# Three expert tiles moved from the attention loop to the stretch after it, and three finished between the steps of the last schedule

## What was changed

`EXPERT_AT` names 13 units in place of 16, so `IN_LOOP` is 13: five expert tiles in the sixth chunk, four in the seventh, four in the eighth. The full tiles after the loop are then 13 to 20, eight in place of five. VectorE's order in the loop follows. Three of the eight, tiles 15, 16 and 17, are finished inside the last schedule, each with the copy of the turned rows of the tile three later (18, 19, 20), between its steps on VectorE; tiles 18 and 19 are finished after it. The row of unused matmuls that TensorE runs ahead of the `down` of tile 20 has 4 in place of 16.

```diff
-EXPERT_AT = ((5, (9, 11, 13, 15, 17, 19)), (6, (6, 8, 12, 14, 17)), (7, (6, 10, 12, 14, 16)))
+EXPERT_AT = ((5, (9, 11, 13, 15, 17)), (6, (6, 9, 12, 15)), (7, (6, 9, 12, 15)))
...
+            def finish_and_take(x):
+                finish_tile(x)
+                if IN_LOOP + 5 <= x + 3 < FULL:
+                    take_turned(x + 3)
+
             def schedule(counts, lo, hi):
...
                     link(dve.tensor_tensor(tiles_e[:], tiles_e[:], done_e[:], ALU.subtract))
+                if lo == FULL:
+                    finish_and_take(IN_LOOP + 2)
...
                 link(dve.tensor_tensor(started[:, 0:n, :], b3(cum_e[:], [P, n, E], 1), b3(tile_i, [P, n, E], 2),
                                        ALU.is_le))
+                if lo == FULL:
+                    finish_and_take(IN_LOOP + 3)
                 dve.tensor_reduce(tile_x, started[:, 0:n, :], AX.X, ALU.add)
                 link(dve.tensor_tensor(began[:, 0:n, :], started[:, 0:n, :], b3(tiles_e[:], [P, n, E], 1),
                                        ALU.mult))
                 link(dve.tensor_reduce(start, began[:, 0:n, :], AX.X, ALU.add))
+                if lo == FULL:
+                    finish_and_take(IN_LOOP + 4)
                 link(dve.tensor_tensor(start, tile_i, start, ALU.subtract))
...
             schedule(run[:], FULL, NT)
             dve.sem_inc(sched_ready, 1)
-            for x in range(IN_LOOP + 2, FULL - 1):
-                finish_tile(x)
-                if IN_LOOP + 5 <= x + 3 < FULL:
-                    take_turned(x + 3)
+            for x in range(IN_LOOP + 5, FULL - 1):
+                finish_and_take(x)
             take_turned(FULL)
             take_turned(FULL + 1)
             finish_tile(FULL - 1)
...
                 if x == FULL - 1:
 
-                    for _ in range(16):
+                    for _ in range(4):
                         pe.matmul(acc[:, 0:P], ident[:], ident[:], start=True, stop=True)
```

More of the change, by code:

```diff
@@ L1377, in _ @@
             loop_up(4)
-            loop_turn(5)
             loop_gate(4)
             take_block(blocks[3])
-            loop_up(5)
-            loop_gate(5)
             s, blocks = QC + 2, chunk_blocks[QC + 2]
@@ L1394, in _ @@
             ranks()
+            loop_turn(5)
+            loop_up(5)
+            loop_gate(5)
             loop_turn(6)
+            take_block(blocks[1])
             loop_up(6)
+            loop_gate(6)
             loop_turn(7)
-            loop_gate(6)
             loop_up(7)
-            take_block(blocks[1])
             loop_gate(7)
+            take_block(blocks[2])
             loop_turn(8)
             loop_up(8)
-            loop_turn(9)
             loop_gate(8)
[L1406 to L1411, removed]
             take_block(blocks[3])
@@ L1426, in _ @@
             schedule_full(EARLY_TILES, FULL)
+            loop_turn(9)
+            loop_up(9)
+            loop_gate(9)
+            loop_turn(10)
+            take_block(blocks[1])
+            loop_up(10)
+            loop_gate(10)
             loop_turn(11)
@@ L1429, in _ @@
             loop_gate(11)
-            take_block(blocks[1])
+            add_bias, residual, last_moments, turned_rows, centre_logits, offsets, row_shifts, normal_rows, logits, shares, ranks = post_parts(NCH - 1)
+            add_bias()
             loop_turn(12)
+            take_block(blocks[2])
             loop_up(12)
@@ L1434, in _ @@
             loop_gate(12)
-            loop_up(13)
             loop_turn(14)
[L1437 to L1448, removed]
+            assert IN_LOOP == 13
             take_block(BLOCKS - 1)
```

## The computation

```python
def attention(x, w_q, w_k, w_v, g_q, g_k, w_o, b_o, gamma, beta):      # x: 2 x 2048 x 128
    x_norm = layernorm(x) * gamma + beta
    q, k, v = heads(x_norm @ w_q), heads(x_norm @ w_k), heads(x @ w_v)  # 16 heads of 8
    q, k = l2_normalize(q), l2_normalize(k)
    resonance = 0.5 + 0.5 * tanh((einsum('bhqd,bhkd->bhqk', q, k) - 0.27) * 15.0)
    gate_q = 0.25 + 0.75 * sigmoid(q @ g_q)
    gate_k = 0.25 + 0.75 * sigmoid(k @ g_k)
    fused = (resonance * gate_q[..., :, None] * gate_k[..., None, :]) @ v
    return merge(fused) @ w_o + b_o

def experts(t, switch_w, switch_b, w1, b1, w2, b2):                     # 8 experts, 128 -> 512 -> 128
    prob = softmax(t @ switch_w + switch_b)
    e = argmax(prob)                                                    # one expert for each token
    return (gelu(t @ w1[e] + b1[e]) @ w2[e] + b2[e]) * max(prob)

x = x + attention(layernorm(x), ...)
x = x + experts(layernorm(x), ...)
```

## Baseline

| | before |
|---|---|
| time, median of 3 runs (lowest to highest) | 1045.47 us (1043.5 to 1046.61) |
| the profiled execution: its own time, its span | 1046.65 us, 1044.9 us |
| granted TensorE clock, mean | 0.991 |
| busy: PE, ACT, DVE, POOL | 90%, 94%, 38%, 10% |
| last sigmoid of the attention begins | 969.2 us |
| one tile after the loop on ScalarE: gelu; copies of its weights (L661, L662) | 1.15 us; 0.63 and 0.72 us |
| the same on TensorE: up; down; transpose | 1.13; 1.16; 0.27 us |
| the same on VectorE: bias (L1470), finished row (L1185), turned rows copied (L1463) | 0.29; 0.35; 0.28 us |
| ScalarE idle between the last gelu of a full tile and its next work | 988.2 to 991.0 us |
| transpose of the first rows of the last 18 tiles (L1786) | 994.34 us |
| first gelu of the last 18 tiles (L684), the last (L690) | 997.99 us, 1032.62 us |

### Its profile

One profiled execution on the slowest core, in us unless ns is written; L12 is line 12 of the kernel. 1 busy time (PEld: TensorE's weight loads), 2 busy tenths in 40 slices (PEclk: granted clock), 3 DMA queues, 4 the chain that ended last, 5 costly groups with the idle time before them and its releaser, 6 DMA issues.

```text
span 1044.9 us, 19232 instructions
## 1 busy us (share of the span) xinstructions
PE 941.4 (90%) x7645; PEld 315.3 (30%) x7645; DVE 397.1 (38%) x1242; ACT 984.9 (94%) x817; POOL 101.2 (10%) x145
## 2 busy tenths in 40 slices
PE   8899999998899988998999989899999989999985
PEld 7222222222122212221222212133222222233685
DVE  7655353532334205330434213233432233323664
ACT  2899999899999999999999999999999999999775
POOL 2000000001010000100010000201011100221333
PEclk9999999999999999999999999999999999999998
DMA  5200000000000000000200000200000000720031
GB/s 130 66 2 2 1 2 1 2 1 21 1 19 4 1 1 2 21 1 1 87 22 1 2 1 2 62 9 16 9 18 14 6 4 2 216 55 11 30 95 34
DMA packets 30938, 25.31 MB, mean 24 GB/s; under 512 B 8170, under 2 KB 28271, under 8 KB 30849
## 3 DMA queue, kind: packets, MB, share of 16 engines
q1 hardware_dynamic: 27632, 17.62, 6.3%
q0 software_dynamic: 2784, 6.33, 1.8%
q10 hardware_dynamic: 432, 0.13, 0.0%
HBM read 12.33 MB, written 12.20 MB: 23 GB/s over the span
## 4 chain that ended last, share of the span: by engine, by line
ACT 37%; PE 30%; issue 25%; DVE 6%; POOL 1%; DMA 1%; ACTq 0%; SPq 0%; DVEq 0%; POOLq 0%
ACT ring L630 35%; PE psum L1742 14%; PE psum L1724 6%; PE psum L1804 2%; PE psum L1816 1%; DVE ft L996 1%; ACT work L641 1%; PE psum L1512 1%; PE psum L1645 1%; PE psum L1698 0%; PE psum L1524 0%; PE psum L1550 0%; DMA slot_rows<-rows,slot_i 0%; DVE work L803 0%; PE psum L1558 0%
## 5 line engine op out<-in xcount | busy, mean ns | idle before, releaser
L630 ACT ACTIVATE ring<-psum 128x1536 f32<-128x1536 f32 (+1 forms) x683 | 926.7, 1615 | 13.7 <-PE psum L1724 13.5
L1742 PE MATMUL psum<-ring,vw 128*32 128x512 f32 x4096 | 547.7, 607 | 22.1 <-DVE ft L996 15.6
L1724 PE MATMUL psum<-qm,kw 32*128 32x512 f16 x2048 | 267.1, 385 | 59.0 <-ACT ring L630 58.2
L1724 PEld LDWEIGHTS psum<-qm,kw 32*128 32x128 f16 x2048 | 66.2, 91 | 513.7 <-ACT ring L630 489.7
L1742 PEld LDWEIGHTS psum<-ring,vw 128*32 128x32 f32 x4096 | 81.6, 108 | 141.4 <-issue 132.7
L996 DVE SCALAR_TENSOR_TENSOR ft<-psum,own_rows,ft 128x512 f32<-128x512 f32 x40 | 30.0, 750 | 171.5 <-PE psum L1742 171.4
L542 POOL DMA_INDIRECT slot_rows<-rows,slot_i x32 | 31.9, 997 | 627.7 <-DVE slot_i L1109 619.8
L531 POOL DMA_INDIRECT out_dram<-fo,fr x39 | 38.0, 975 | 282.1 <-DVE fo L1185 276.9
L1172 DVE COPY work<-psum 128x128 f32<-128x128 f32 x18 | 5.3, 292 | 79.5 <-PE psum L1692 79.3
L1192 DVE TENSOR_TENSOR work<-psum,work 128x512 f32<-128x512 f32 x16 | 11.1, 692 | 58.9 <-PE psum L1698 58.9
L803 DVE SCALAR_TENSOR_TENSOR work<-psum,rs,qk_beta 128x256 f32<-128x256 f32 x32 | 13.9, 479 | 46.2 <-PE psum L1512 46.2
(11 more groups left out here) (222 smaller groups left out, 654.1 us busy)
## 6 DMA issues: line engine op xcount, KB each, us to landing
slot_rows<-pad_rows SPq DMA_DIRECT2D x8, 645.0 KB, 9.2
fr<-slot_rows SPq DMA_DIRECT2D x39, 129.0 KB, 2.1
xres<-in_L_attn_x_dram SPq DMA_DIRECT2D x8, 256.0 KB, 4.5
experts<-in_L_ffn_w_dram SPq DMA_DIRECT2D x8, 256.0 KB, 3.2
kw<-in_L_ffn_w_dram SPq DMA_DIRECT2D x8, 256.0 KB, 3.9
out_dram<-fo,fr POOLq DMA_INDIRECT x39, 2.3
experts<-in_L_ffn_b_dram SPq DMA_DIRECT2D x32, 0.5 KB, 2.5
experts<-in_L_ffn_b_dram SPq DMA_DIRECT2D x8, 64.0 KB, 3.2
```

The costliest lines, as they stand in the source:

```text
L630: act.activation(ring[:, r0:r0 + n, :], psum[:, b0:b0 + n, :], ACT.Sigmoid, scale=SHARP / SPLIT ** 2, bias=-SHARP * THRESHOLD).then_inc(si ...
L1724: last = pe.matmul(psum[:, u % BUFS * UNIT + t % UNIT, :], kw[rows_j, at:at + P], qm[rows_j, s % Q_SLOTS, g, :], start=True, stop=True, ti ...
L1742: last = pe.matmul(acc[QR * j:QR * (j + 1), :], vw[:, at:at + QR], ring[:, slot_of[q * HG + j], :], start=(q in block_of), stop=(q + 1 in ...
```

## Forecast, written ahead of the run

The prediction took ScalarE to set the loop's pace and the last schedule to delay the final 18 tiles: 1045.5 - 1.8 + 3.8 = 1047.5 us. It predicted 1047.3 us, range 1043.8 to 1050.0.

## Timing with the edit

About level: a run takes 0.36% more time than it did.

The changed kernel takes 1048.32 us (median of 10 runs, 1046.11 to 1052.57) against 1044.24 us of the kernel before (10 runs, 1043.22 to 1046.61). The ratio of the means is 1.0036, with a 95% interval of 1.0021 to 1.0051: 3.8 us slower (2.2 to 5.3 us; the two medians are 4.1 us apart). The profiled execution of the changed kernel took 1047.96 us with a span of 1046.1 us. The traced pair is only 1.3 us apart: the traced execution of the kernel before (1046.65 us) was as slow as the slowest of its ten. The rest of the text therefore counts from a mark that both traces have.

The account below looks back on a forecast made before the run.

Parts of the forecast that it names:

- Step 1: In the loop, three tiles fewer at 0.6 us each take 1.8 us off, all of it on the path.
- Step 2: After the loop, the last schedule has 1.3 us of slack, and 2.8 us of finishing and copying stand inside it.
- Step 3: Inside the last schedule, VectorE also waits 2.3 us, as copies need transposes that TensorE reaches late; schedule made near 995.1 us.
- Step 4: After the loop, the fetch goes out near 995.9 us and the last 18 tiles come 3.8 us later.
- Step 5: After the loop, ScalarE alone, with three more tiles of 2.5 us, would shift the last 18 tiles by only 1.2 us.
- Step 6: Ahead of the last 18 tiles, 12 unused matmuls fewer change nothing, as TensorE waits there for the rows.
- The way to a faster kernel: Loop tiles cost 1.04 us each, VectorE does not wait in the schedule, only ScalarE's 1.2 us shift remains: 1043.6 us.
- the likeliest of its three cases, within 0.3%: Whole kernel: time within 0.3% of the kernel before, chance 0.60; faster by more had 0.12, slower by more 0.28.

## Review

### Why the prediction had the late schedule right, one wait wrong and the loss too low

**The main cause.** The kernel is 3.8 us slower (ratio 1.0036, 1.0021 to 1.0051) because finishing three tiles between the steps of the last schedule makes that schedule 4.4 us later, counted from the slots of the last chunk (11.47 us in place of 7.04), and the last 18 tiles can't be fetched without it. Their fetch comes 3.15 us later in the traces (12.27 in place of 9.12), their first gelu 2.57 us later (17.58 in place of 15.01), and they run at the same pace as before, so that none of it comes back: from the first gelu to the last 34.7 us, and 34.6 before. The loop gives back only 1.5 us. With a schedule as late as that forced on the kernel before, all tiles where they were, it took 1048.80 us, a ratio of 1.0038 (1.0024 to 1.0053), or 4.0 us. Less the loop's 1.5 us that is 2.5 of the 3.8 us. The other 1.3 us lie inside the intervals (2.2 to 5.3 us for the change) and are not explained.

**Finishing them elsewhere does not save it.** With the three tiles finished behind the schedule, the schedule was as early as before the change and the time was still 1048.84 us, a ratio of 1.0034: in its trace TensorE then waited 3.15 us for rows that VectorE copies, ScalarE 2.87 us for a weight buffer that a finished tile frees. That trace is of the slowest execution (1054.76 us), so it shows which waits take the schedule's place and not what they cost in a usual one. And with only about as much more work on ScalarE as three tiles bring (6.8 us), the kernel before took 1047.04 us, a ratio of 1.0023. The stretch between the last chunk's slots and the first rows of the last 18 tiles has idle time on every engine, but in none of these runs did the three tiles fit in it on all of them at once.

**Step 1, three tiles fewer take 1.8 us off the loop, and all of it is on the path.** Right, and hardly too large: the loop went from 944.9 to 943.4 us, 1.5 us or 0.5 us a tile. The last 212 steps, which hold all the tiles, went from 294.6 us (in all four traces with 16 tiles) to 293.0 (in three of the four with 13). The forecast's 0.6 us a tile came from 6.5 us over about eleven tiles; the row that it read has ten, which gives 0.65. What a tile costs there is about ScalarE's own sigmoid (0.63 us at its shortest).

**Step 2, the schedule has 1.3 us of slack, and work of 2.8 us stands inside it.** Right. The rows of the last chunk had been the last link before the fetch, with `sched_ready` 1.3 us ahead of them; in the changed kernel the schedule is the last link. The work inside came to 2.4 us, since instructions in a row overlap a little.

**Step 3, VectorE waits 2.3 us inside the schedule, all of it for transposes.** The sum of the waits was near (1.85 us), but most of what was waited for was something else. The transposes cost 0.65 and 0.16 us. The largest wait, 1.04 us, was for the scatter of tile 13: tile 17 is written to the same of four buffers, and that scatter stands on GpSimd behind the four of the last chunk's rows. In the loop nobody had waited for it. The prediction never looked at the buffers that a finished tile needs, which change hands later when fewer tiles are done in the loop. With six buffers in place of four the kernel took 1046.80 us, a ratio of 1.0016 (1.0005 to 1.0028); the scatter's wait was gone and the transposes cost 1.2 us in place of 0.8, so 0.4 us of the scatter's wait had hidden one for a transpose. The Trainium skill ("DMA: Bandwidth & Descriptors", the section on the anatomy of one DMA) gives a DMA a fixed cost of about 2.0 us, most of it the confirmation that it has landed; the chain of waits agrees, with 2.29 us from the start of that scatter to its landing.

**Step 4, the fetch 3.8 us later, the last 18 tiles with it.** Right in kind; its size is not settled. In the traced pair the fetch came 3.15 us later and the last gelu 2.66 us, less than forecast. The runs say more: the whole change cost 3.8 us where the forecast had 2.0 (3.8 less 1.8), so that behind the loop some 5.3 us were lost, and the late schedule forced alone cost 4.0 us where the last gelu of its trace came 2.98 us later. One reason for the gap lies in the trace of the kernel before. It is of an execution of 1046.65 us, where the median is 1044.24, and TensorE's granted clock was 0.57 and 0.58 in the 4 us after 996 us, with 5.89 us from the fetch to the first gelu, against 5.31 in the changed kernel at full clock. Of 33 more runs of that kernel the 19 with a mean granted clock of 0.993 or more took 1042.6 to 1045.2 us, and the 14 with 0.992 or less 1045.6 to 1049.2; the traced one, with 0.991, is of the slower kind. The low clock is not the whole reason: with 4 unused matmuls in place of 16 the same kernel ran at 0.989 to 0.993 and took 1045.04 us. Nor was it shown that the rows of the last chunk landed late in that trace. The fetch went out 9.12 us after the slots there, and 8.01, 8.88 and 9.10 in the three other traces in which that landing came last; in the one with 8.01 the last gelu came only 0.44 us sooner.

**Step 5, ScalarE's three more tiles alone would shift the last 18 by only 1.2 us.** Probably too low: about that load forced alone cost 2.4 us (ratio 1.0023, 1.0013 to 1.0034), and 1.5 us at the last gelu of its trace. The gaps that the forecast named do not give its figure (three tiles of 2.5 us in 2.8 and 4.6 us leave 0.1 us over); 1.2 us comes out when TensorE's first matmuls for those tiles, at 995.8 us before, must wait for the first weights, which ScalarE would have copied at about 997.0. What makes the rest is not shown. TensorE's granted clock fell to 0.50 in that stretch, but in the trace of the kernel before it was at 0.57 there too. It did no harm here, as the first rows came later than ScalarE's weights (turned at 995.95 us, weights copied by 995.0).

**Step 6, the 12 matmuls fewer bring nothing and cost nothing.** Right for the kernel before: with 4 in place of 16 its ratio was 0.9999 (0.9989 to 1.0009). For the changed kernel it is open: with 16 in place of 4 it took 1048.28 us, a ratio of 1.0027 (1.0014 to 1.0040), so that up to about 1 us of the loss could be theirs.

**The way to a faster kernel** asked for 1.04 us a tile in the loop, the recorded duration of its sigmoid, and for no wait of VectorE inside the schedule. Neither held. A tile cost 0.5 us there, since recorded durations overlap: the attention's sigmoids are recorded with a median of 1.62 us where one follows the other every 1.345 us. And VectorE waited 1.85 us.

The forecast of 1047.3 us, with a range of 1043.8 to 1050.0, holds the measured 1048.32 us. But the likeliest of its three cases, within 0.3%, did not come: the kernel is slower by 0.36% (0.21 to 0.51). And that the number lies so near is in part luck. The forecast started from 1045.5 us for the kernel before, the median of three runs, where ten runs gave 1044.24: 1.2 us too high at the start made up for about half of a change that was some 2 us too small.

### What to carry to other kernels

Moving work out of a saturated loop into a stretch with idle engines pays by the bottleneck engine's own instruction (0.5 us a tile here) and costs by what it delays in the stretch, so look for the one serial chain there, here the schedule, and count how much slack it has (1.3 us) before putting anything inside it. Check also what each moved piece waits for, buffers that a DMA must free as well as operands: a wait that was always long over in the loop can come due behind other DMAs. And before a sum is built on one trace, see where its execution lies among the kernel's times: here the pair of traces differed by 1.3 us and the kernels by 3.8.

### What the runs showed of the hardware

In these traces TensorE's granted clock fell where it had waited for its operands after the loop. With the tiles finished behind the schedule it sat idle from 990.04 to 993.18 us, and the granted clock was 0.56, 0.50 and 0.50 in the three stretches of 2 us from 992 on (0.50 is the lower of its two levels, 1.2 of 2.4 GHz), with the eight matmuls of one tile taking 2.08 us in place of 1.13. In the kernel before it was idle for 1.84 and 0.93 us, with one transpose between, and the clock stood at 0.57 and 0.58 from 996 to 1000 us:

```profile
994.00:996.00 2.00, 0.74 (x5) 0.55 (x6) 0.34 (x2) 0.00 (x0) 0.00 (x0) 1.00 0.61 160
996.00:998.00 2.00, 2.00 (x13) 2.00 (x12) 1.49 (x4) 0.01 (x1) 0.37 (x1) 0.57 0.42 115
998.00:1000.00 2.00, 2.00 (x13) 2.00 (x12) 0.82 (x2) 1.88 (x3) 0.60 (x1) 0.58 0.54 148
```

The changed kernel, with waits of 0.71 and 0.92 us at that place, kept the full clock. The Trainium skill ("TensorE: Matmul & The Clock Gate", part 1) has the same two levels and puts them down to how busy the engine has been; these traces agree.
